# Local attention: where the queries are normalised, how the row maximum is subtracted, and the order of the work

### What does this kernel compute?

```python
def l2norm(t):
    return t / jnp.maximum(jnp.linalg.norm(t, axis=-1, keepdims=True), 1e-12)

def attn_layer(x, Wqkv, qs, ksc, Wo):
    ...
    qkv = x @ Wqkv
    q, k, v = jnp.split(qkv, 3, -1)
    ...
    q = l2norm(q) * qs
    k = l2norm(k) * ksc
    freqs, scale = rotary_tables(n)
    cos, sin = (jnp.cos(freqs), jnp.sin(freqs))
    q = q * cos * scale + rotate_half(q) * sin * scale
    inv = 1.0 / scale
    k = k * cos * inv + rotate_half(k) * sin * inv
    out = local_attention(q, k, v)
    ...

def local_attention(q, k, v):
    ...
    sim = jnp.einsum('bhwie,bhwje->bhwij', bq, bk2) * QK_SCALE      # 8.0
    sim = jnp.where(mask, -jnp.finfo(sim.dtype).max, sim)
    attn = jax.nn.softmax(sim, -1)
    out = jnp.einsum('bhwij,bhwje->bhwie', attn, bv2)
    ...
```

### What does the change do?

Queries are multiplied by their inverse norm on VectorE, as the keys are, before TensorE transposes them. The factor 8 moves into the table of the rotary embedding. The logits then need only the maximum taken off, and VectorE does that for four heads in one operation (`take_max`), for all 16; ScalarE has no part in it any more, and `rq8`, `nb` and their operations are gone. The orders of the loop bodies, several lags and the banks are new. The lists of VectorE and TensorE and the banks are shown in full, those of ScalarE and GpSimd as they are after.

```diff
@@ vector
+            def norm_heads(T, par, j, made):
+                part = t1[:, par, j * INNER:(j + 1) * INNER].rearrange("p (h d) -> p h d", d=HD)
+                dve.wait_ge(u_made, 2 * T + j + 1)
+                dve.tensor_tensor(part, part, rn[:, par, j * H:(j + 1) * H].unsqueeze(2).to_broadcast([P, H, HD]), ALU.mult).then_inc(made, 1)
+
+            def q_norm(n, par):
+                T = 2 * n + par
+                dve.wait_ge(rn_made, T + 1)
+                norm_heads(T, par, 0, qn_made)
+
             def k_norm(n, par):
                 T = 2 * n + par
                 dve.wait_ge(rn_made, T + 1)
-                need(dve, logits_dve, 2 * (T - 1))
-                need(dve, logits_act, 2 * (T - 1))
-                dve.tensor_scalar(rq8[:, par, :].rearrange("p (j e i) -> p j e i", e=2, i=4),
-                                  rn[:, par, 0:H].rearrange("p (j i e) -> p j e i", i=4, e=2), 8.0, None, ALU.mult).then_inc(rq8_made, 1)
...
+                norm_heads(T, par, 1, kn_made)
...
-            def neg_max(n, par, j):
...
-            def scale_logits(n, par, g):
-
+            def take_max(n, par, g):
                 T = 2 * n + par
                 dve.wait_ge(sm_made, 4 * T + g + 1)
-                dve.wait_ge(rq8_made, T + 1)
-                for h in range(4 * g, 4 * g + 4):
-                    e = dve.tensor_scalar(Sm[:, par, h, :], Sm[:, par, h, :], mx[:, par, h:h + 1], rq8[:, par, h:h + 1], ALU.subtract, ALU.mult)
-                e.then_inc(logits_dve, 1)
+                part = Sm[:, par, 4 * g:4 * g + 4, 0:P]
+                dve.tensor_tensor(part, part, mx[:, par, 4 * g:4 * g + 4].unsqueeze(2).to_broadcast([P, 4, P]), ALU.subtract).then_inc(logits_made, 1)
...
             def step(n, p):
+                on(take_max, n, p, 3, 1)
+                on(ffn_out, n, p, 6)
+                on(masked, n, p, 3, 2)
+                on(masked, n, p, 3, 3)
+                on(take_max, n, p, 3, 2)
+                on(take_max, n, p, 3, 3)
+                on(gate, n, p, 5)
+                on(q_norm, n, p, 2)
+                on(rope, n, p, 1, 1)
+                on(residual, n, p, 4)
+                on(rope, n, p, 1, 2)
+                on(k_norm, n, p, 2)
+                on(ln_stats, n, p, 4)
+                on(sumsq, n, p, 1)
+                on(ln_apply, n, p, 4)
+                on(inv_den, n, p, 3)
+                on(rope, n, p, 1, 3)
+                on(rope, n, p, 0, 0)
                 on(masked, n, p, 2, 0)
                 on(masked, n, p, 2, 1)
-                on(ffn_out, n, p, 5)
-                on(neg_max, n, p, 2, 0)
-                on(scale_logits, n, p, 2, 0)
-                on(masked, n, p, 2, 2)
-                on(masked, n, p, 2, 3)
-                on(scale_logits, n, p, 2, 2)
-                on(neg_max, n, p, 2, 1)
-                on(rope, n, p, 0, 0)
-                on(gate, n, p, 4)
-                on(residual, n, p, 3)
-                on(rope, n, p, 0, 1)
-                on(rope, n, p, 0, 2)
-                on(ln_stats, n, p, 3)
-                on(k_norm, n, p, 1)
-                on(ln_apply, n, p, 3)
-                on(inv_den, n, p, 2)
-                on(rope, n, p, 0, 3)
-                on(sumsq, n, p, 0)
+                on(take_max, n, p, 2, 0)
@@ tensor
             def turn_qk(m, par, n, p, j):
                 T = 2 * m + par
                 if j == 0:
-                    pe.wait_ge(u_made, 2 * T + 1)
+                    pe.wait_ge(qn_made, T + 1)
...
-                pe.wait_ge(logits_act if g in (1, 3) else logits_dve, 2 * T + g // 2 + 1)
+                pe.wait_ge(logits_made, 4 * T + g + 1)
...
             def step(n, p):
-                on(scores, n, p, 3, n, p, 0)
-                on(ffn_down, n, p, 6, n, p)
-                on(values, n, p, 2, n, p, 1)
-                on(scores, n, p, 3, n, p, 1)
-                on(qk, n, p, 1, n, p, 0)
+                on(values, n, p, 2, n, p, 0)
                 on(qk, n, p, 1, n, p, 1)
                 on(turn_logits, n, p, 3, n, p, 0)
                 on(qk, n, p, 1, n, p, 2)
                 on(turn_logits, n, p, 3, n, p, 1)
+                on(turn_logits, n, p, 3, n, p, 2)
+                on(turn_logits, n, p, 3, n, p, 3)
                 on(project, n, p, 4, n, p)
-                on(turn_logits, n, p, 3, n, p, 2)
-                on(attend, n, p, 3, n, p, 0)
-                on(turn_logits, n, p, 3, n, p, 3)
+                on(turn_qk, n, p, 2, n, p, 0)
+                on(values, n, p, 2, n, p, 1)
                 on(turn_xm, n, p, 4, n, p)
-                on(turn_qk, n, p, 2, n, p, 0)
-                on(turn_qk, n, p, 2, n, p, 1)
+                on(qk, n, p, 1, n, p, 3)
                 on(dens, n, p, 3, n, p)
                 on(turn_back, n, p, 4, n, p)
-                on(qk, n, p, 1, n, p, 3)
+                on(turn_x, n, p, 0, n, p)
+                on(turn_qk, n, p, 2, n, p, 1)
+                on(turn_qk, n, p, 2, n, p, 2)
+                on(attend, n, p, 3, n, p, 0)
+                on(turn_qk, n, p, 2, n, p, 3)
+                on(qk, n, p, 0, n, p, 0)
+                on(turn_z, n, p, 4, n, p)
                 on(attend, n, p, 3, n, p, 1)
-                on(values, n, p, 1, n, p, 0)
-                on(turn_z, n, p, 4, n, p)
-                on(turn_qk, n, p, 2, n, p, 2)
-                on(turn_qk, n, p, 2, n, p, 3)
-                on(turn_x, n, p, 0, n, p)
+                on(scores, n, p, 2, n, p, 0)
                 on(ffn_up, n, p, 4, n, p)
+                on(scores, n, p, 2, n, p, 1)
+                on(ffn_down, n, p, 5, n, p)
@@ constants
-    rope = np.stack([cos * scale, sin * scale * sign, cos * inv, sin * inv * sign], 1).astype(f)
+    rope = np.stack([cos * scale * 8, sin * scale * sign * 8, cos * inv, sin * inv * sign], 1).astype(f)
```

More of the change, by code:

```diff
@@ L1371, in local_transformer @@
     rn = sb("inv_norm", [P, 2, 2 * H])
-    rq8 = sb("q_logit_scale", [P, 2, H])
     qT = sb("qT", [P, 2, H // 2, P])
@@ L1376, in local_transformer @@
     mx = sb("row_max", [P, 2, H])
-    nb = sb("neg_max", [P, 2, H])
     PT = sb("weights_T", [P, 2, H, P])
@@ L1410, in local_transformer @@
     qk_turned, qT_copied, kT_copied, kprev_scaled = sem("qk_turned"), sem("qT_copied"), sem("kT_copied"), sem("kprev_scaled")
-    scores_done, sm_made, rq8_made, nb_made, logits_dve, logits_act = (sem(n) for n in ("scores_done", "sm_made", "rq8_made", "nb_made", "logits_dve", "logits_act"))
+    scores_done, sm_made, qn_made, logits_made = (sem(n) for n in ("scores_done", "sm_made", "qn_made", "logits_made"))
     logits_turned, pt_made, av_done, o_copied, dens_done, dn_copied, r16_made, ot_made, y_done, xm_made = (sem(n) for n in (
@@ L1440, in local_transformer @@
     USES = [
[L1441 to L1447, removed]
+        ("values0", 5, 2),
         ("qk1", 4, 1),
-        ("turn_logits0", 5, 3),
+        ("turn_logits0", 2, 3),
         ("qk2", 1, 1),
-        ("turn_logits1", 2, 3),
-        ("project", 0, 4),
+        ("turn_logits1", 0, 3),
         ("turn_logits2", 2, 3),
-        ("attend0", 5, 3),
         ("turn_logits3", 3, 3),
+        ("project", 5, 4),
         ("turn_qk0", 0, 2),
-        ("turn_qk1", 2, 2),
-        ("dens", 4, 3),
-        ("qk3", 3, 1),
-        ("attend1", 0, 3),
[L1461 to L1464, removed]
+        ("values1", 3, 2),
+        ("qk3", 4, 1),
+        ("dens", 2, 3),
+        ("turn_x", 5, 0),
+        ("turn_qk1", 1, 2),
+        ("turn_qk2", 0, 2),
+        ("attend0", 2, 3),
+        ("turn_qk3", 5, 2),
+        ("qk0", 1, 0),
+        ("attend1", 0, 3),
+        ("scores0", 3, 2),
+        ("scores1", 5, 2),
+        ("scores2", 2, 2),
+        ("scores3", 3, 2),
+        ("ffn_down", 0, 5)]
     BANK = {use: bank[b] for use, b, _ in USES}
@@ L1595, in step @@
             def step(n, p, i=None, l=None):
-                if i == 4:
-                    reload(ff_done, 1, load_w1, l)
-                on(spread_dens, n, p, 4)
                 if i == 5:
                     reload(y2_done, 1, load_w2, l)
+                if i == 3:
+                    reload(y_done, 1, load_wo, l)
                 if i == 1:
                     reload(v_done, 2, load_wv, l)
[L1603 to L1606, removed]
                 if i == 0:
                     reload(qk_done, 4, load_wqk, l)
+                on(pack_dens, n, p, 3)
                 on(row_dens, n, p, 3)
+                on(first_window, n, p, 2)
+                on(spread_dens, n, p, 3)
+                if i == 3:
+                    reload(ff_done, 1, load_w1, l)
             for n in range(PAIRS):
@@ L1676, in norms @@
                 need(pool, kn_made, T - 1)
+                need(pool, qn_made, T - 1)
                 pool.tensor_tensor(rn[:, par, :], ssc[:, par, :], neg_half[:, :], ALU.pow).then_inc(rn_made, 1)
@@ L1716, in step @@
                 on(fetch, n, p, 0)
-                on(rope_sum, n, p, 2, 1)
+                on(pick_mask, n, p, 2)
```

(58 more changed lines are left out.)

### What did one profiled run look like?

The page is one execution under the profiler, slowest core; times in us unless marked ns, Lnnn a source line. Parts: engine busy times, 40 slices in busy tenths (PEclk is TensorE's granted clock), DMA queues, the critical chain, the costliest instruction groups (busy, mean ns, idle before and its releaser), DMA issues.

```text
span 5246.7 us, 166280 instructions
## 1 busy us (share of the span) xinstructions
PE 4847.6 (92%) x53444; PEld 3439.5 (66%) x53444; DVE 4037.6 (77%) x14341; ACT 3751.3 (71%) x8217; POOL 3524.7 (67%) x2665
## 2 busy tenths in 40 slices
PE   8989998869999999999999999999999999999997
PEld 5767775646666666666666666666666666666665
DVE  6822224578888888888888888888888888888885
ACT  2334445448888888888888888888888888888885
POOL 4600002467777887877777787777787777877774
PEclk9989999989999999999999999999999999999998
DMA  1010000021111211112111111111121111211111
GB/s 41 0 33 0 0 0 11 1 62 37 37 37 37 58 40 37 39 37 53 41 39 39 37 51 45 37 37 37 45 53 37 38 37 37 57 39 39 37 37 45
DMA packets 165859, 186.26 MB, mean 36 GB/s; under 512 B 82481, under 2 KB 98105, under 8 KB 164633
## 3 DMA queue, kind: packets, MB, share of 16 engines
q1 hardware_dynamic: 165784, 185.33, 14.0%
HBM read 129.82 MB, written 3.67 MB: 25 GB/s over the span
## 4 chain that ended last, share of the span: by engine, by line
PE 39%; DVE 25%; issue 9%; POOL 4%; DVEq 2%; DMA 0%; POOLq 0%; ACT 0%; SPq 0%; ACTq 0%
DVE logits L1931 8%; DVE logits L1914 7%; PE bank L2141 5%; PE bank L2040 5%; PE bank L2023 4%; PE bank L2103 4%; PE bank L2114 3%; PE bank L2059 3%; PE bank L2088 3%; PE bank L2072 3%; POOL ln_var_eps L1710 2%; PE bank L2029 2%; DVE qk_roped L1882 2%; DVE rope_sin_part L1884 2%; DVE rope_sin_part L1883 1%
## 5 line engine op out<-in xcount | busy, mean ns | idle before, releaser
L1677 POOL TENSOR_TENSOR inv_norm<-sumsq_clamped,neg_half 128x32 f32<-128x32 f32 x192 | 1049.4, 5465 | 23.4 <-POOL sumsq_clamped L1674 15.2
L1668 POOL TENSOR_TENSOR qk_roped<-qk_roped,rope_sin_part 128x1024 f32<-128x1024 f32 x384 | 906.9, 2362 | 8.7 <-DVE rope_sin_part L1884 8.7
L2023 PE MATMUL bank<-wqk,x_shift_T 128*128 128x512 f32 x1536 | 793.9, 619 | 19.1 <-ACT x_shift_T L1741 1.1
L1801 ACT ACTIVATE logits<-logits,neg_max,q_logit_scale 128x128 f32<-128x128 f32 x1536 | 631.2, 484 | 218.9 <-DVE neg_max L1923 218.9
L1931 DVE TENSOR_SCALAR logits<-logits,row_max,q_logit_scale 128x128 f32<-128x128 f32 x1536 | 785.8, 572 | 0.2 <-issue 0.2
L2072 PE MATMUL bank<-identity,logits 128*128 128x128 f32 x3072 | 481.3, 279 | 144.2 <-DVE logits L1931 142.2
L2072 PEld LDWEIGHTS bank<-identity,logits 128*128 128x128 f32 x3072 | 349.9, 141 | 402.9 <-issue 386.2
L1696 POOL TENSOR_TENSOR attn_out_T<-attn_out_T,inv_denoms 128x512 f32<-128x512 f32 x384 | 483.8, 1280 | 188.5 <-DMA inv_denoms<-row_scratch 187.4
L1809 ACT ACTIVATE weights_T<-bank 128x512 f32<-128x512 f32 x768 | 444.8, 595 | 199.1 <-PE bank L2072 196.9
L1710 POOL TENSOR_SCALAR ln_var_eps<-ln_mean_var 128x1 f32<-128x1 f32 x192 | 145.6, 758 | 612.5 <-DVE ln_mean_var L1955 612.1
L1882 DVE TENSOR_TENSOR qk_roped<-bank,rope_tab 128x512 f32<-128x512 f32 x768 | 511.0, 665 | 8.8 <-ACT squares L1758 8.8
(11 more groups left out here) (248 smaller groups left out, 12109.1 us busy)
## 6 DMA issues: line engine op xcount, KB each, us to landing
inv_denoms<-row_scratch SPq DMA_DIRECT2D x384, 256.0 KB, 3.9
v_first_window<-v SPq DMA_DIRECT2D x383, 128.0 KB, 2.4
wqk<-in_L_ffn_Wqkv SPq DMA_DIRECT2D x6, 1024.0 KB
wv<-in_L_ffn_Wqkv SPq DMA_DIRECT2D x6, 512.0 KB
wo<-in_L_ffn_Wo SPq DMA_DIRECT2D x6, 512.0 KB
denoms_packed<-denoms_rows SPq DMA_DIRECT2D x192, 8.0 KB
row_scratch<-inv_denoms_packed SPq DMA_DIRECT2D x192, 8.0 KB, 1.4
out<-layer_x SPq DMA_DIRECT2D x4, 512.0 KB, 4.4
```

The costliest lines, as they stand in the source:

```text
L1668: pool.tensor_tensor(t1[:, par, part], t1[:, par, part], t2[:, part], ALU.add).then_inc(u_made, 1)
L1677: pool.tensor_tensor(rn[:, par, :], ssc[:, par, :], neg_half[:, :], ALU.pow).then_inc(rn_made, 1)
L1801: e = act.activation(Sm[:, par, h, :], Sm[:, par, h, :], ACT.Identity, bias=nb[:, par, h:h + 1], scale=rq8[:, par, h:h + 1])
L2023: pe.matmul(BANK[f"qk{j}"][:, :], xsT[:, par, :], wqk[:, j * 512:(j + 1) * 512], start=True, stop=True).then_inc(qk_done, 1)
```

### What were the times without the change?

| | before |
|---|---|
| median of 3 runs | 5231.76 us |
| the profiled execution: its time, its span | 5248.59 us, 5246.7 us |
| TensorE busy (matmuls) | 4847.6 us, 92% |
| VectorE busy | 4037.6 us, 77% |
| ScalarE busy | 3751.3 us, 71% |
| GpSimd busy | 3524.7 us, 67% |
| mean granted TensorE clock | 0.985 |

### Did it help?

Run time went up by 2.0%.

The kernel after takes 5339.51 us (median of 4 runs, 5329.19 to 5344.1), the kernel before 5233.77 us: a ratio of 1.0198, 95% interval 1.0175 to 1.022. It is slower by 106 us, where 164 us less were forecast.

A forecast was written before the change was run, and what follows sets the result against it. The prediction took TensorE's idle time as the bound, 1.15 us x 192 tiles = 220 us, and expected about three quarters back: 0.85 us x 192 = 163 us, so 5070 us, range 4965 to 5185 us.

The forecast's parts named there:

- the lengths of VectorE's operations: VectorE, per tile: 4.1 us scaling and 0.5 us maxima go, 1.23 and 2.5 us come, leaving it about 0.9 us shorter.
- TensorE's idle time as the bound: Tile loop: the gain is bounded by TensorE's idle 1.15 us a tile, 220 us; about three quarters was expected back.
- the rest: TensorE idle time expected to stay: third logits group soon reuses the first's bank, and VectorE is nearly as full.
- ScalarE's share: ScalarE in the tile loop: loses 3.3 us a tile and its 1.1 us wait for the negated maximum.
- The strongest way to a slower kernel: Queries' transposition waits for inverse norm and normalisation; outgrowing the gain by 0.5 us a tile gives about 5330 us.

### Why was the prediction wrong?

**The main cause.** VectorE's operations with two SBUF operands (and the old scaling of the logits, which reads them from SBUF) and GpSimd's operations on SBUF block each other when they fall together, and the changed kernel has more of this. With GpSimd's two large kinds of operation replaced by ones of about the same length that touch almost nothing, the kernel after took 4979.61 us and the kernel before 5003.36 us, where they take 5339.51 and 5233.77 us: without the collisions the changed kernel is the faster one by 24 us, and with them it is the slower one by 106 us.

**The step that failed: the lengths of VectorE's operations.** The forecast took off what the profile showed for the old scaling, 191.5/47 = 4.1 us a tile, and added the new operations at 1.23 us (normalisation of the queries) and 0.61 us (each of four subtractions); VectorE was to be 0.9 us a tile shorter. The first number held collisions and the others did not, and for new collisions the forecast had no term. With the collisions away the old scaling was busy 429.1/192 = 2.2 us a tile; 1.9 us of the 4.1 were waiting. The new operations, also without collisions, take 497.8/192 = 2.6 us for the four subtractions and 1.2 us for the queries' normalisation, and besides the negated maxima (0.5 us) a small operation of 0.2 us that the forecast did not count goes (`q_logit_scale`). In all, VectorE's busy time without the collisions is 3672.2 us in the kernel before and 3907.1 us in the changed one: 1.2 us a tile longer, not shorter. The collisions put on VectorE (4037.6 - 3672.2)/192 = 1.9 us a tile before and (4395.7 - 3907.1)/192 = 2.5 us after. So VectorE became 1.9 us a tile longer, where 0.9 us less were forecast.

The trace of the kernel before shows the two lengths of the old scaling: four of them take 3.04 us beside GpSimd's multiplication by the inverse denominators and 1.11 us beside its inverse norm.

```profile
3014.99 3.04 DVE L1931 TENSOR_SCALAR logits<-logits,row_max,q_logit_scale 128x128 f32<-128x128 f32 x4
3019.63 1.11 DVE L1931 TENSOR_SCALAR logits<-logits,row_max,q_logit_scale 128x128 f32<-128x128 f32 x4
```

```profile
3015.40 2.53 POOL L1696 TENSOR_TENSOR attn_out_T<-attn_out_T,inv_denoms 128x512 f32<-128x512 f32 x2 [1.56 <-DMA inv_denoms<-row_scratch]
...
3018.49 5.46 POOL L1677 TENSOR_TENSOR inv_norm<-sumsq_clamped,neg_half 128x32 f32<-128x32 f32 x1 [0.16 <-POOL sumsq_clamped L1674]
```

**GpSimd was taken as untouched.** Its operations are the same ones after the change, but they are lengthened in turn: its addition of a bias row from 456 to 1398 ns, its scaling of the old keys from 1576 to 2418 ns, the rotary sum from 2362 to 2577 ns. Its busy time rose from 3524.7 to 3755.6 us. The forecast had no term for it.

**The new orders have a share in it.** With the new operations put into the orders of the kernel before, a normalisation took 1294 ns, with the new orders 1881 ns, and undisturbed 1212 ns; the bias addition and the scaling of the old keys also kept their old lengths there (452 and 1593 ns). The subtractions collided in both (1005 and 1016 ns). Orders that keep the shorter wait and set the normalisations beside GpSimd's inverse norm were not tried.

**TensorE's idle time as the bound: the form was right, the sign was not.** TensorE idled 54 us in 1000 and was to get three quarters of it back. It idles 80 us after. With the collisions away it idles 24 us in 1000, and a wait that the forecast had named as the rest is there: the third group of logits waits until the bank of the first has been read, 21.0 us in 1000 (19.3 us in the kernel after as it is). Which chain sets the pace with the collisions stays open. In every second tile a turn through the inverse denominators' DMA, GpSimd's multiplication, key scaling and rotary sum, VectorE's normalisation of the keys and sum of squares, and the next inversion takes 21.6 us, a tile's time. That this turn sets the pace is read from the timeline and was not tested by itself. Its waits are about as long with the collisions away (85.4 and 75.7 us over the span, against 89.3 and 72.2 us), where TensorE is nearly full. What was tested is that neither engine's length alone does: 1.07 us a tile less in VectorE's sum of squares left the kernel at 5379.76 us, 2.5 us less in GpSimd's inverse norm left it at 5342.6 us. The second fits the turn, as the inverse norm is not on it. The first is on it and did not help: in that kernel the inverse denominators landed 7.8 us after their inversion instead of 7.2 us in the tiles compared, and the subtractions ahead collided more. With half of the columns in the colliding operations themselves the kernel took 5056.68 us.

**ScalarE's share was nearly right and could not help.** It lost (3751.3 - 3197.7)/192 = 2.9 us of busy time a tile where 3.3 us were forecast, and no ScalarE operation is on the turn above.

**The strongest way to a slower kernel came out at its time, 5330 us, but by chance.** It was that the transposition of the queries waits for GpSimd's inverse norm and VectorE. TensorE does wait there, but with that wait taken away and VectorE's work kept, the kernel took 5348.4 us: the wait is where VectorE's lateness shows. The danger itself was real: the new operations in the old orders took 5773.22 us, and there TensorE had 2.6 us a tile of this wait.

**The shared port.** The Trainium skill, SBUF — State Buffer, section "Who interferes with whom", says that a VectorE instruction with two SBUF inputs contends with a GpSimd instruction that reads SBUF, that `tensor_scalar` can too, that `tensor_reduce` never does, and that the second to issue is blocked for the whole of the other instruction. The traces agree with the pairs: 1016 for 689 ns, 1881 for 1212 ns and 572 for 342 ns where the first two clauses hold, 2286 ns for the reduction with the collisions and without, and 667 and 669 ns with and without the collisions for the rotary product, which reads PSUM. They do not agree with the length of the block where GpSimd makes powers: beside an inverse norm of 5.46 us two subtractions took 1.29 us. Priced as work on a shared port, the change takes a scaling of 2.2 us a tile off it and puts 3.8 us on it.

### What carries over to other kernels?

A mean duration from a busy trace is not the work of an operation: before adding and subtracting such means, look whether the same instruction has two lengths in the timeline, and use the short one for the work and the rest as a collision that may go or come. An operation with two SBUF operands on VectorE beside a GpSimd that works on SBUF is not free even where both engines have idle time; place it beside GpSimd work that touches little (here the 5.46 us of inverse norms), or feed it from PSUM, as the rotary product is that kept its 0.67 us. A new order changes which operations meet, so count the collisions again with it. Where two engines block each other, shortening one of them can move its next operation into another collision or before another wait, so test such a step instead of summing it.

### What did the runs show of the hardware?

- A GpSimd power over 12 or 32 elements per partition, 2.3 to 5.5 us long, did not hold up VectorE's two-operand operations: with powers in the place of GpSimd's two large kinds of operation they took 689 and 1212 ns. That fits a block that lasts as long as data is moved and not as long as the GpSimd instruction lasts in the profile; no run shows it more closely.
- The other way round GpSimd's powers were held up: the 12-element power took 2280 ns on average in the kernel before and 2525 ns in the kernel after, where VectorE has more two-operand work.
- Two subtractions of 512 columns, 1.3 us undisturbed, took 4.46 us between two GpSimd operations: one VectorE operation was held up after another.
- With the new operations in the old orders TensorE was busy 880 of 1000 us and had waits of up to 4.6 us, and the granted clock was 0.95 in that stretch, against 0.99 to 1.00 in the same stretch of all the other kernels but one (0.98). TensorE's busy time over the span was 5017.3 us, against 4847.6 us in the kernel before, for the same 53444 matmuls. So a part of the 556 us by which that kernel was slower is clock.
